# Five early units, and 20 of 46 down projections by three passes over high and low parts

## The chip, the cores and the metric

The kernel runs on 8 cores of one Trainium2 chip. Every core takes 512 of the 4096 tokens and does the same work on them, and no core waits for another. The time is the device time of the slowest core in microseconds (us).

## The reference, cut to what matters

One layer on x of shape 16 x 256 x 128: x + LRU(norm(x)) + FFN(norm(x)), all in float32.

```python
def _route(x, gate_w, gate_bias):        # sigmoid scores; 4 of 8 groups, then 8 of 64 experts; normed weights
    ...
def _mlp(x, gw, uw, dw):
    return jax.nn.silu(x @ gw.T) * (x @ uw.T) @ dw.T
expert_out = jax.vmap(lambda gw_, uw_, dw_: _mlp(x, gw_, uw_, dw_))(Wg, Wu, Wd)   # 64 experts, inner size 88
routed = jnp.einsum('eth,te->th', expert_out, rw)
shared = _mlp(x, Sg, Su, Sd)                                                     # inner size 176
# LRU: h_t = lambda * h_(t-1) + gamma * (B @ x_t), complex, along 256 steps; y = Re(C @ h) + D * x
```

## The kernel before, in words

A **unit** is 128 rows of the inner dimension (two rows of each of the 64 experts), or 88 rows for the two shared units 0 and 1. There are 46 units. Units 2 to 45 come in 11 groups of four, and the weights of one group are one transfer of 768 KB: a **block** of gate weights, one of up weights and one of down weights. Block b belongs to group b // 3 and is of kind b % 3 (0 gate, 1 up, 2 down).

For each unit TensorE (PE) makes gate and up. Each is three passes (`three_passes`, L869 to L871) over operands split into a rounded high part and a low part, the rest: high x high, low x high, high x low. ScalarE (ACT) takes the silu of gate (L542). VectorE (DVE) multiplies up by the token's routing weight (`up`, L683) and then by silu (`product`, L699), which gives the unit's hidden tile in `hid`. PE then multiplies this tile by the down weights and adds into one bank, `p_y` (`down`, L904). Down is one matmul of unsplit float32 operands, and it shows as two records in the trace.

The split of a weight block is two operations: ACT copies the high part (`block_hi`, L519), GpSimd (POOL) subtracts for the low part (`block_lo`, L419). Only gate and up blocks are split.

Each engine has its own queue, written out in order. PE's loop runs over units: gate and up of unit u, then the downs that `DOWN_TRAIL` lets go in that turn. Below, slot u is this turn of the loop, on PE or, with the same index, on another engine. ACT's loop has silu(u) first in each slot, then the block copies that `SLOT_OF` puts there, then one step of the recurrence. DVE's has up(u), a step of the recurrence, product(u). POOL's has the block subtractions and steps of the recurrence.

The routing weights are late: DVE works on them until about 19 us. Units made before that are **early** (`EARLY` = 8): ACT copies their silu and up out of PSUM (`up_out`, L547). For the first five (`PRE`) POOL multiplies silu by up (`pre_product`, L436) and DVE applies the weight (`weighted`, L690). For units 5, 6 and 7 DVE weights up (L678) and multiplies two tiles in SBUF (L699). ACT's copy of the turned weights, `weight_T` (L591), comes behind the weighting of unit 7. Gate results lie in three banks, from unit 16 on in four. A gate bank is free when its unit's hidden tile is made.

The recurrence (LRU) lies between: its drives are two three-pass products on PE (`drive`), its angles two DVE steps (`less_a`, `less_b` in slots 15 and 16, L795), its rotations POOL products (L460) with DVE sums (`rotated`, L803, slots 24, 26, 35 and 39), and its scan four DVE instructions (L811, slots 27 to 29). These DVE steps read both inputs from SBUF. The up and product steps of units from 8 on read one from PSUM.

SP's queue starts the loads. Raw weights have a ring of `RAW_RING` = 6 groups, and the load of group i waits until group i - 6 is no longer needed.

Of the kernel before, what the change touches and what calls it, by code (L numbers as in the profile page):

```python
# [55 lines left out]
def build(nc, x_tok, x_feat, small, shared_down, lru_mats, routed, out):  # L56
# [29 lines left out]
    with ctx:  # L86
# [43 lines left out]
        raw_w = sb("raw_w", [P, RAW_RING, KINDS, W])  # L130
        w_parts = [sb(f"w_{h}", [P, W_RING, 2, W], F32R) for h in ("hi", "lo")]

        up_w = sb("up_w", [P, UP_RING, T])
        hid = sb("hid", [P, RING, T])

        time_t = sb("time_t", [P, SEQ])
# [19 lines left out]
        def part(k):  # L156
# [28 lines left out]

        spare = [lru[:, 2 + k, :] for k in range(4)] + [a[:, :, :].rearrange("p s d -> p (s d)")
                                                        for a in (x_in, x_norm)]
        early_silus = [hid[:, k, :] for k in range(RING)] + [spare[0], spare[2]]
        early_ups = [early_up[:, k, :] for k in range(RING)] + [spare[1], spare[5]]

# [27 lines left out]
        w_hi_ready = sem("w_hi_ready")  # L218
        w_lo_ready = sem("w_lo_ready")

        early_ready, pre_ready = sem("early_ready"), sem("pre_ready")
        g_ready, u_ready, silu_ready, up_ready, hid_ready, y_done = (
            sem(s) for s in ("g_ready", "u_ready", "silu_ready", "up_ready", "hid_ready",
                             "y_done"))
# [36 lines left out]
        def last_unit(i):  # L261
# [4 lines left out]


        HEAD_BLOCKS = [0, 1, 3, 4, 6, 7]
# [11 lines left out]
        def wait_block_lo(eng, b):  # L280
            eng.wait_ge(w_lo_ready, BLOCK_ORDER.index(b) + 1)

        def wait_hid(eng, u):

            if u < SC:
                eng.wait_ge(pre_ready, u + 1)
            else:
                eng.wait_ge(hid_ready, u - SC + 1)

        def wait_up(eng, u):  # L290
            eng.wait_ge(up_ready, u - PRE + 1)

        def wait_place_free(eng, u):
            eng.wait_ge(y_done, u - RING + 1)

        def wait_bank_free(eng, u, bank):

            v = max((v for v in range(u) if bank in (GATE_BANK[v], UP_BANK[v])), default=None)
            if v is None:
                if banks[bank] is p_s:  # L300
                    eng.wait_ge(drive_moved, 2)
                return
            if bank == UP_BANK[v]:

                if v < EARLY:
                    eng.wait_ge(early_ready, v + 1)
                else:
                    wait_up(eng, v)
            elif v < EARLY:
                eng.wait_ge(silu_ready, v + 1)  # L310
            else:
                wait_hid(eng, v)
# [8 lines left out]
        def wait_part_free(eng, b):  # L321

            i = b // KINDS
            if i >= W_RING:
                eng.wait_ge(u_ready, last_unit(i - W_RING) + 1)

        def hid_place(u):

            if u < EARLY:
                return early_silus[u][0:rows(u), :]  # L330
            return hid[:, u % RING, :]

# [12 lines left out]
        def _(sp):  # L345
# [10 lines left out]
            for i in range(2, GROUPS):  # L356
                if i >= RAW_RING:

                    for kind in range(2):
                        wait_block_lo(sp, (i - RAW_RING) * KINDS + kind)  # L360
                    sp.wait_ge(y_done, last_unit(i - RAW_RING) + 1)
# [10 lines left out]
        def _(pool):  # L372
# [126 lines left out]
            def state_lo_im():  # L499
# [4 lines left out]
                       40: state_lo_im}  # L504
            for u in range(EARLY - 1, U - GU):
                for b in slot_blocks(u):
                    block_lo(b)
                if u in between:
                    between[u]()

        @block.scalar
        def _(act):
# [75 lines left out]
            def weight_out():  # L588

                act.wait_ge(up_ready, EARLY - PRE)  # L590
                act.activation(weight_T[:, :], p_s[:, :], ACT.Copy, scale=ROUTED_SCALE).then_inc(weight_T_ready, 1)  # L591
# [8 lines left out]
            def state_hi_im():  # L600
                state_hi(1)

            recurrence = {9: weight_out, 11: angle, 13: turns, 14: whole_turns, 23: decay_table, 18: sine, 19: cosine,
                          20: drive_tables, 38: state_hi_re, 41: state_hi_im}
            DRIVE_OUT_SLOTS = [12, 14]

# [5 lines left out]
            for u in range(U):  # L612
                silu(u)
                if u < EARLY:
                    up_out(u)
                if u in DRIVE_OUT_SLOTS:
                    drive_out(DRIVE_OUT_SLOTS.index(u))
                for b in head.get(u, []) + slot_blocks(u):
                    block_hi(b)
                if u == 6:  # L620
                    lru_hi()
# [4 lines left out]
        def _(dve):  # L626
# [43 lines left out]
            def up(u):  # L670
                if u - UP_RING >= PRE:

                    wait_hid(dve, u - UP_RING)
                if u < EARLY:

                    dve.wait_ge(weight_turned, 1)
                    dve.wait_ge(early_ready, u + 1)
                    dve.scalar_tensor_tensor(up_w[:, u % UP_RING, :], early_ups[u], ROUTED_SCALE, p_s[:, :],  # L678
                                             ALU.mult, ALU.mult).then_inc(up_ready, 1)
                else:  # L680
                    dve.wait_ge(weight_T_ready, 1)
                    dve.wait_ge(u_ready, u + 1)
                    dve.tensor_tensor(up_w[:, u % UP_RING, :], banks[UP_BANK[u]][:, :], weight_T[:, :],  # L683
                                      ALU.mult).then_inc(up_ready, 1)

            def weighted(u):

                dve.wait_ge(weight_turned, 1)
                dve.wait_ge(pre_ready, u + 1)
# [3 lines left out]
            def product(u):  # L693
                gate = early_silus[u] if u < EARLY else banks[GATE_BANK[u]][:, :]
                wait_up(dve, u)
                dve.wait_ge(silu_ready, u + 1)
                if u >= EARLY:
                    wait_place_free(dve, u)
                dve.tensor_tensor(hid_place(u), gate, up_w[:, u % UP_RING, :], ALU.mult).then_inc(hid_ready, 1)  # L699

# [71 lines left out]
            for s in range(SUB):  # L772
# [15 lines left out]
                                   w_inv.unsqueeze(2).unsqueeze(3).to_broadcast([P, SUB, E, R]), ALU.mult))  # L788

            angle, turns, less = (angles[:, k, :] for k in range(3))  # L790

# [22 lines left out]
            def carry():  # L814
# [29 lines left out]
        def _(pe):  # L844
# [50 lines left out]
            def down(u):  # L895
                first, last = u == 0, u == U - 3
                if u == 0:
                    pe.wait_ge(sdown_loaded, 16)
                if u == SC:
                    pe.wait_ge(first_down_loaded, 16)  # L900
                if u >= SC + GU and (u - SC) % GU == 0:
                    pe.wait_ge(raw_loaded[(u - SC) // GU], 16)
                wait_hid(pe, u)
                pe.matmul(p_y[:, :], full_down(u), hid_place(u), start=first, stop=last).then_inc(y_done, 1)  # L904

# [58 lines left out]

            DRIVE_BEHIND = [7, 9]

# [64 lines left out]
```

## Time and profile before

| | before |
|---|---|
| time, median of 3 runs | 127.54 us (127.24 to 127.55) |
| the profiled execution's own time | 127.0 us |
| its span on the slowest core (core 1) | 125.2 us |
| spans of the eight cores | 121.5 to 125.2 us |
| mean granted TensorE clock | 0.971 (core 1) to 1.000 (core 5) |
| PE busy on core 1 | 117.8 us (94%) |

The span runs from the first to the last instruction of a core. The profiled execution took 1.8 us more than its longest span. A matmul record overlaps the next one, so what a pass costs is read from the distance between starts. POOL and DVE records that wait for a port of the memory show the wait as part of their duration.

### The profile page before, as it was taken

What the parts mean: (1) busy time and instruction counts of PE and PEld (TensorE: products, weight loads), DVE (VectorE), ACT (ScalarE), POOL (GpSimd) and SP (SyncE); (2) the same over time, 40 slices, a digit from 0 to 9 for tenths busy, and PEclk for the clock granted to TensorE, in tenths of its full rate; (3) what the DMA queues carried; (4) which work ended last, traced back from release to release, by engine and by line L of the source; (5) the groups of instructions that cost most, each with busy time, mean ns of one, the idle gap of its engine ahead of it and who ended that gap; (6) DMA issues with size and microseconds to landing.
All of it is one profiled execution on the core that took longest, in us unless ns stands there. A gap on an engine that the chain in (4) does not pass through costs nothing.

```text
span 125.2 us, 1392 instructions; the slowest of 8 cores (121.5 to 125.2 us)
## 1 busy us (share of the span) xinstructions
PE 117.8 (94%) x424; PEld 77.3 (62%) x424; DVE 84.7 (68%) x163; ACT 51.9 (41%) x97; POOL 55.9 (45%) x62
## 2 busy tenths in 40 slices
PE   6999999997299999999999999999999999999991
PEld 2474787663265776766767667666676676766670
DVE  0756994899981446857567788996767748787522
ACT  4039999710340634363733623514424351421100
POOL 3427999999130210180299640474590650400000
PEclk9999999999756999999999999999999999999999
DMA  3999999200600034016034034000000000000002
GB/s 89 151 279 312 302 359 291 92 0 0 232 20 0 0 65 186 0 18 236 5 81 173 0 82 169 0 3 0 0 5 0 0 0 0 0 0 0 0 0 84
DMA packets 2842, 10.12 MB, mean 81 GB/s; under 512 B 315, under 2 KB 1043, under 8 KB 2835
## 3 DMA queue, kind: packets, MB, share of 16 engines
q1 hardware_dynamic: 2835, 10.04, 26.0%
q8 instruction: 3, 0.05, 0.1%
q14 instruction: 4, 0.03, 0.1%
HBM read 9.78 MB, written 0.26 MB: 80 GB/s over the span
## 4 chain that ended last, share of the span: by engine, by line
PE 71%; issue 7%; DMA 6%; ACT 5%; DVE 4%; POOL 4%; SPq 1%; DVEq 0%; POOLq 0%
PE p_y L904 27%; PE p_u L871 7%; PE p_u L870 7%; PE p_u L869 7%; DMA raw_w<-routed 6%; PE p_g L869 6%; PE p_g L871 5%; PE p_g L870 5%; POOL hid L436 4%; PE p_s L871 2%; PE p_s L870 2%; PE p_s L869 2%; ACT w_hi L519 2%; DVE up_w L678 2%; ACT hid L542 1%
## 5 line engine op out<-in xcount | busy, mean ns | idle before, releaser
L683 DVE TENSOR_TENSOR up_w<-p_u,weight_T 128x512 f32<-128x512 f32 x38 | 26.2, 689 | 25.2 <-PE p_u L871 25.2
L419 POOL TENSOR_TENSOR w_lo<-raw_w,w_hi 128x512 fp32r<-128x512 f32 x22 | 28.6, 1310 | 26.9 <-ACT w_hi L519 26.9
L904 PE MATMUL p_y<-hid,raw_w 128*128 128x512 f32 x80 | 40.5, 592 | 0.0
L542 ACT ACTIVATE p_g<-p_g 128x512 f32<-128x512 f32 x31 | 18.1, 582 | 42.2 <-PE p_g L871 42.2
L869 PE MATMUL p_g<-x_hi,w_hi 128*128 128x512 f32 x37 | 26.3, 710 | 3.2 <-DVE hid L699 3.1
L699 DVE TENSOR_TENSOR hid<-p_g,up_w 128x512 f32<-128x512 f32 x30 | 20.6, 687 | 0.8
L869 PE MATMUL p_u<-x_hi,w_hi 128*128 128x512 f32 x44 | 17.8, 405 | 0.3 <-POOL w_lo L419 0.3
L871 PE MATMUL p_u<-x_lo,w_hi 128*128 128x512 f32 x44 | 17.7, 402 | 0.0
L904 PEld LDWEIGHTS p_y<-hid,raw_w 128*128 128x128 f32 x80 | 14.9, 188 | 4.4 <-issue 1.0
L870 PE MATMUL p_u<-x_hi,w_lo 128*128 128x512 f32 x44 | 17.6, 399 | 0.0
L871 PE MATMUL p_g<-x_lo,w_hi 128*128 128x512 f32 x37 | 14.8, 399 | 0.0
L870 PE MATMUL p_g<-x_hi,w_lo 128*128 128x512 f32 x37 | 14.7, 398 | 0.0
L519 ACT CAST w_hi<-raw_w 128x512 fp32r<-128x512 f32 x22 | 13.7, 624 | 2.0 <-DMA raw_w<-routed 2.0
L869 PEld LDWEIGHTS p_g<-x_hi,w_hi 128*128 128x128 f32 x37 | 7.1, 191 | 11.6 <-issue 6.5
L870 PEld LDWEIGHTS p_g<-x_hi,w_lo 128*128 128x128 f32 x37 | 7.2, 193 | 7.0 <-issue 6.7
L869 PEld LDWEIGHTS p_u<-x_hi,w_hi 128*128 128x128 f32 x44 | 8.4, 191 | 2.5 <-POOL w_lo L419 0.7
L871 PEld LDWEIGHTS p_u<-x_lo,w_hi 128*128 128x128 f32 x44 | 8.4, 190 | 2.1
L870 PEld LDWEIGHTS p_u<-x_hi,w_lo 128*128 128x128 f32 x44 | 8.4, 191 | 1.8
L542 ACT ACTIVATE p_s<-p_s 128x512 f32<-128x512 f32 x7 | 4.1, 582 | 10.5 <-PE p_s L871 10.5
L871 PEld LDWEIGHTS p_g<-x_lo,w_hi 128*128 128x128 f32 x37 | 7.1, 191 | 1.6
L849 PE MATMUL p_y<-zeros 128*128 128x512 bf16 x14 | 5.4, 556 | 1.2 <-DVE zeros L627 1.2
L436 POOL TENSOR_TENSOR hid<-hid,early_up 128x512 f32<-128x512 f32 (+1 forms) x5 | 6.3, 1281 | 0.0
(167 smaller groups left out, 137.7 us busy)
## 6 DMA issues: line engine op xcount, KB each, us to landing
raw_w<-routed SPq DMA_DIRECT2D x10, 768.0 KB, 6.8
raw_w<-routed SPq DMA_DIRECT2D x1, 512.0 KB, 7.3
x_in<-x_tok SPq DMA_DIRECT2D x2, 128.0 KB, 2.8
raw_w<-routed SPq DMA_DIRECT2D x1, 256.0 KB, 9.1
raw_lru<-lru_mats SPq DMA_DIRECT2D x1, 256.0 KB, 9.0
x_res<-x_feat SPq DMA_DIRECT2D x1, 256.0 KB, 13.2
y_feat<-early_up SPq DMA_DIRECT2D x2, 128.0 KB, 1.8
small_in<-small SPq DMA_DIRECT2D x1, 242.0 KB, 4.7
```

Source lines behind the costliest of these rows:

```text
L419: pool.tensor_tensor(block_part(b, 1), raw_block(b), block_part(b, 0).bitcast(F32), ALU.subtract).then_inc(w_lo_ready, 1)
L436: pool.tensor_tensor(place, place, early_ups[u][0:rows(u), :], ALU.mult).then_inc(pre_ready, 1)
L519: act.copy(block_part(b, 0), raw_block(b)).then_inc(w_hi_ready, 1)
L542: act.activation(early_silus[u][0:rows(u), :] if u < EARLY else gate, gate, ACT.Silu).then_inc(silu_ready, 1)
L678: dve.scalar_tensor_tensor(up_w[:, u % UP_RING, :], early_ups[u], ROUTED_SCALE, p_s[:, :], ALU.mult, ALU.mult).then_inc(up_ready, 1)
L683: dve.tensor_tensor(up_w[:, u % UP_RING, :], banks[UP_BANK[u]][:, :], weight_T[:, :], ALU.mult).then_inc(up_ready, 1)
L699: dve.tensor_tensor(hid_place(u), gate, up_w[:, u % UP_RING, :], ALU.mult).then_inc(hid_ready, 1)
L849: pe.matmul(p_y[:, :], zeros[:, 0:P], zeros[:, :], start=True, stop=True)
L869: pe.matmul(out_, w_hi, m_hi, start=start, stop=False)
L870: pe.matmul(out_, w_lo, m_hi, start=False, stop=False)
L871: return pe.matmul(out_, w_hi, m_lo, start=False, stop=stop)
L904: pe.matmul(p_y[:, :], full_down(u), hid_place(u), start=first, stop=last).then_inc(y_done, 1)
```

## The change

`EARLY` goes from 8 to 5, and `PRE` is gone: the five early units are all multiplied on POOL and weighted on DVE, the last three of them interleaved with the first weighted ups. The blocks 6 and 7 are subtracted ahead of the fifth early product. `weight_T` is copied right after slot 6, as soon as the weights are turned. Units 5, 6 and 7 then go as all later ones.

Groups 2, 3, 5, 7 and 9 (20 units) get their down projection by three passes. Their down blocks are split as the others are, and so is each hidden tile: ACT copies the high part (`hi`), and the low part is a subtraction on POOL for 13 units (`lo`) or on DVE for 7 (`unit_lo`: 16, 22, 24, 30, 32, 38 and 40), whose hidden tile stays in the gate bank until then. The block 14 of group 4 is split as well, and nothing reads its parts. The other 26 downs stay as they were. The trail of the downs gets one unit longer from slot 15 to 39. For room in SBUF the ring of raw weights has 4 groups, not 6.

```diff
-    EARLY = 8
-    PRE = 5
+    EARLY = 5
...
-    DOWN_TRAIL = ((7, 7), (9, 6), (11, 5), (U, 4))
+    HI_TRAIL = ((16, 3), (U, 2))
+    DOWN_TRAIL = ((7, 7), (10, 6), (11, 5), (15, 4), (40, 5), (U, 4))
+    FULL_GROUPS = (0, 1, 4, 6, 8, GROUPS - 1)
...
-    RAW_RING = 6
+    RAW_RING = 4
...
-        SLOT_OF = {9: 7, 10: 8, 12: 11, 13: 12} | {
-            b: (b // KINDS - 1) * GU + b % KINDS for b in range(5 * KINDS, BLOCKS) if b % KINDS < 2}
+        SLOT_OF = {9: 7, 10: 8, 8: 9, 11: 10, 12: 12, 13: 13, 14: 15} | {
+            b: (b // KINDS - 1) * GU + b % KINDS + (b // KINDS == GROUPS - 2)
+            for b in range(5 * KINDS, BLOCKS) if b % KINDS < 2 or b // KINDS not in FULL_GROUPS}
...
+        DVE_LO = [u for u in SPLIT if u >= FOUR_GATES and u % 2 == 0]
+        POOL_LO = [u for u in SPLIT if u not in DVE_LO]
...
-            for u in range(PRE):
+            for u in range(EARLY - 1):
                 pre_product(u)
-            powers()
             for b in HEAD_BLOCKS[4:]:
                 block_lo(b)
+            pre_product(EARLY - 1)
+            powers()
...
+            def lo(u):
+                wait_hi(pool, u)
+                pool.tensor_tensor(hid_parts[1][:, u % RING, :], hid[:, u % RING, :],
+                                   hid_parts[0][:, u % RING, :].bitcast(F32), ALU.subtract).then_inc(lo_ready, 1)
...
-            for u in range(EARLY - 1, U - GU):
+            for u in range(EARLY, U - GU):
+                if u in POOL_LO:
+                    lo(u)
                 for b in slot_blocks(u):
                     block_lo(b)
...
+            def hi(u):
+                wait_hid(act, u)
+                if u - RING in SPLIT:
+                    act.wait_ge(y_done, u - RING + 1)
+                act.copy(hid_parts[0][:, u % RING, :], hid_place(u)).then_inc(hi_ready, 1)
...
+                for v in trailing(u, HI_TRAIL):
+                    if v in SPLIT:
+                        hi(v)
...
-            for u in range(SC, PRE):
-                weighted(u)
-            for u in range(PRE, U):
+            for u in range(EARLY, U):
                 up(u)
                 for f, *k in recurrence.get(u, []):
                     f(*k)
                 if u < U - 1:
                     product(u)
+                if u - EARLY + SC < EARLY:
+                    weighted(u - EARLY + SC)
+                if u - 1 in DVE_LO:
+                    unit_lo(u - 1)
...
+                if (u - SC) % GU == 0:
+                    wait_block_lo(pe, (u - SC) // GU * KINDS + 2)
+                wait_lo(pe, u)
+                moving = [h[:, u % RING, :] for h in hid_parts]
+                three_passes(p_y[:, :], unit_weights(u, 2), moving, first, last).then_inc(y_done, 1)
...
-            DRIVE_BEHIND = [7, 9]
+            DRIVE_BEHIND = [6, 8]
```

## Rows read from the trace of the kernel before

**Rows 1.** The page's first part, core 1: busy us, share of the span, instructions.
```profile
PE 117.8 (94%) x424; PEld 77.3 (62%) x424; DVE 84.7 (68%) x163; ACT 51.9 (41%) x97; POOL 55.9 (45%) x62
```

**Rows 2.** Spans and granted clock by core.
```profile
core 1: 125.2 us, clock 0.971
...
core 5: 121.5 us, clock 1.000
```

**Rows 3.** Timeline of PE, core 1: start, us, what, xcount, idle before and releaser.
```profile
22.28 0.80 PE L869 MATMUL p_g<-x_hi,w_hi 128*128 128x512 f32 x1
...
29.45 1.02 PE L904 MATMUL p_y<-hid,raw_w 128*128 128x512 f32 x2
33.53 0.79 PE L869 MATMUL p_g<-x_hi,w_hi 128*128 128x512 f32 x1 [3.06 <-DVE hid L699]
...
45.51 0.40 PE L869 MATMUL p_g<-x_hi,w_hi 128*128 128x512 f32 x1
...
46.91 1.02 PE L904 MATMUL p_y<-hid,raw_w 128*128 128x512 f32 x2
47.37 0.80 PE L869 MATMUL p_g<-x_hi,w_hi 128*128 128x512 f32 x1
48.00 0.39 PE L870 MATMUL p_g<-x_hi,w_lo 128*128 128x512 f32 x1
...
49.16 1.02 PE L904 MATMUL p_y<-hid,raw_w 128*128 128x512 f32 x2
```

**Rows 4.** Windows of core 1: length, busy us by engine, granted clock (PEclk), DMA.
```profile
34.00:46.00 12.00, 12.00 (x35) 7.55 (x35) 6.20 (x10) 4.10 (x8) 2.56 (x2) 0.77 0.05 20
46.00:60.00 14.00, 14.00 (x52) 9.46 (x51) 8.78 (x14) 6.49 (x14) 2.90 (x3) 1.00 0.34 113
```

**Rows 5.** Timeline of DVE, core 1.
```profile
20.47 0.69 DVE L690 SCALAR_TENSOR_TENSOR hid<-hid,p_s 128x512 f32<-128x512 f32 x1 [1.26 <-PE p_s L881]
...
24.27 4.78 DVE L699 TENSOR_TENSOR hid<-hid,up_w 128x512 f32<-128x512 f32 x1
...
32.06 0.69 DVE L683 TENSOR_TENSOR up_w<-p_u,weight_T 128x512 f32<-128x512 f32 x1
32.78 0.69 DVE L699 TENSOR_TENSOR hid<-p_g,up_w 128x512 f32<-128x512 f32 x1
33.39 0.68 DVE L683 TENSOR_TENSOR up_w<-p_u,weight_T 128x512 f32<-128x512 f32 x1
```

**Rows 6.** Timeline of POOL, core 1, in the same stretch.
```profile
16.59 6.26 POOL L436 TENSOR_TENSOR hid<-hid,early_up 88x512 f32<-88x512 f32 x5
22.82 0.72 POOL L405 TENSOR_TENSOR cols<-cols 128x2 f32<-128x2 f32 x1
23.51 2.53 POOL L419 TENSOR_TENSOR w_lo<-raw_w,w_hi 128x512 fp32r<-128x512 f32 x2
26.01 1.26 POOL L424 TENSOR_TENSOR lru_w_lo<-raw_lru,lru_w_hi 128x512 fp32r<-128x512 f32 x1
27.23 2.95 POOL L419 TENSOR_TENSOR w_lo<-raw_w,w_hi 128x512 fp32r<-128x512 f32 x2
```

**Rows 7.** Timeline of all engines, core 1, 68 to 71 us.
```profile
68.68 0.40 PE L869 MATMUL p_u<-x_hi,w_hi 128*128 128x512 f32 x1
68.88 0.58 ACT L542 ACTIVATE p_g<-p_g 128x512 f32<-128x512 f32 x1 [1.25 <-PE p_g L871]
...
69.37 0.61 ACT L519 CAST w_hi<-raw_w 128x512 fp32r<-128x512 f32 x1
69.38 1.02 PE L904 MATMUL p_y<-hid,raw_w 128*128 128x512 f32 x2
69.68 0.69 DVE L683 TENSOR_TENSOR up_w<-p_u,weight_T 128x512 f32<-128x512 f32 x1 [0.83 <-PE p_u L871]
...
70.06 1.29 POOL L419 TENSOR_TENSOR w_lo<-raw_w,w_hi 128x512 fp32r<-128x512 f32 x1 [0.49 <-ACT w_hi L519]
70.29 1.61 DVE L803 TENSOR_TENSOR lru<-lru 128x512 f32<-128x512 f32 x1
```

**Rows 8.** Timeline of DVE, core 2.
```profile
23.59 6.03 DVE L699 TENSOR_TENSOR hid<-hid,up_w 128x512 f32<-128x512 f32 x1
```

**Rows 9.** DMA issues between 28 and 40 us, core 1: KB, us from issue to landing.
```profile
raw_w<-routed SPq DMA_DIRECT2D x1, 768.0 KB, 4.9
```

More of the change, by code:

```diff
@@ L130, in build @@
         raw_w = sb("raw_w", [P, RAW_RING, KINDS, W])
-        w_parts = [sb(f"w_{h}", [P, W_RING, 2, W], F32R) for h in ("hi", "lo")]
+        w_parts = [sb(f"w_{h}", [P, W_RING, KINDS, W], F32R) for h in ("hi", "lo")]
         up_w = sb("up_w", [P, UP_RING, T])
         hid = sb("hid", [P, RING, T])
+        hid_parts = [sb(f"hid_{h}", [P, RING, T], F32R) for h in ("hi", "lo")]
         time_t = sb("time_t", [P, SEQ])
@@ L182, in build @@
         p_last = [p_s, banks[GATE_BANK[U - 4]]]
[L186 to L189, printed above, removed]
+        early_silus = [hid[:, k, :] for k in range(EARLY)]
+        early_ups = [early_up[:, k, :] for k in range(EARLY)]
         x_loaded = [sem(f"x_loaded{h}") for h in range(2)]
@@ L262, in last_unit @@
             return SC + GU * (i + 1) - 1
+        FULL = [u for u in range(U) if u < SC or (u - SC) // GU in FULL_GROUPS]
+        SPLIT = [u for u in range(U) if u not in FULL]
         HEAD_BLOCKS = [0, 1, 3, 4, 6, 7]
-        SLOT_OF = {9: 7, 10: 8, 12: 11, 13: 12} | {
-            b: (b // KINDS - 1) * GU + b % KINDS for b in range(5 * KINDS, BLOCKS) if b % KINDS < 2}
+        SLOT_OF = {9: 7, 10: 8, 8: 9, 11: 10, 12: 12, 13: 13, 14: 15} | {
+            b: (b // KINDS - 1) * GU + b % KINDS + (b // KINDS == GROUPS - 2)
+            for b in range(5 * KINDS, BLOCKS) if b % KINDS < 2 or b // KINDS not in FULL_GROUPS}
         LATER_BLOCKS = sorted(SLOT_OF, key=SLOT_OF.get)
         BLOCK_ORDER = HEAD_BLOCKS + LATER_BLOCKS
+        DVE_LO = [u for u in SPLIT if u >= FOUR_GATES and u % 2 == 0]
+        POOL_LO = [u for u in SPLIT if u not in DVE_LO]
         def slot_blocks(u):
@@ L281, in wait_block_lo, with wait_hi, wait_lo @@
             eng.wait_ge(w_lo_ready, BLOCK_ORDER.index(b) + 1)
+        def wait_hi(eng, u):
+            eng.wait_ge(hi_ready, SPLIT.index(u) + 1)
+        def wait_lo(eng, u):
+            if u in DVE_LO:
+                eng.wait_ge(lo_dve, DVE_LO.index(u) + 1)
+            else:
+                eng.wait_ge(lo_ready, POOL_LO.index(u) + 1)
+        HID_ORDER = [5, 2, 6, 3, 7, 4] + list(range(8, U))
         def wait_hid(eng, u):
@@ L287, in wait_hid @@
             else:
-                eng.wait_ge(hid_ready, u - SC + 1)
+                eng.wait_ge(hid_ready, HID_ORDER.index(u) + 1)
         def wait_up(eng, u):
-            eng.wait_ge(up_ready, u - PRE + 1)
+            eng.wait_ge(up_ready, u - EARLY + 1)
         def wait_place_free(eng, u):
-            eng.wait_ge(y_done, u - RING + 1)
+            v = u - RING
+            if v in FULL:
+                eng.wait_ge(y_done, v + 1)
+            else:
+                wait_lo(eng, v)
         def wait_bank_free(eng, u, bank):
@@ L330, in hid_place @@
                 return early_silus[u][0:rows(u), :]
-            return hid[:, u % RING, :]
+            return banks[GATE_BANK[u]][:, :] if u in DVE_LO else hid[:, u % RING, :]
         def by_time(a):
@@ L693, in product @@
             def product(u):
-                gate = early_silus[u] if u < EARLY else banks[GATE_BANK[u]][:, :]
                 wait_up(dve, u)
                 dve.wait_ge(silu_ready, u + 1)
-                if u >= EARLY:
+                if u >= RING and u not in DVE_LO:
                     wait_place_free(dve, u)
-                dve.tensor_tensor(hid_place(u), gate, up_w[:, u % UP_RING, :], ALU.mult).then_inc(hid_ready, 1)
+                dve.tensor_tensor(hid_place(u), banks[GATE_BANK[u]][:, :], up_w[:, u % UP_RING, :],
+                                  ALU.mult).then_inc(hid_ready, 1)
             def last_product():
@@ L896, in down @@
                 first, last = u == 0, u == U - 3
[L897 to L904, printed above, removed]
+                if u in FULL:
+                    if u == 0:
+                        pe.wait_ge(sdown_loaded, 16)
+                    if u == SC:
+                        pe.wait_ge(first_down_loaded, 16)
+                    if u >= SC + GU and (u - SC) % GU == 0:
+                        pe.wait_ge(raw_loaded[(u - SC) // GU], 16)
+                    wait_hid(pe, u)
+                    pe.matmul(p_y[:, :], full_down(u), hid_place(u), start=first, stop=last).then_inc(y_done, 1)
+                    return
+                if (u - SC) % GU == 0:
[3 more added lines that the diff above has]
+                three_passes(p_y[:, :], unit_weights(u, 2), moving, first, last).then_inc(y_done, 1)
             def last_downs():
```

47 lines of the change are left out of this document (25 added, 22 removed).

## The prediction

> **What bounds the kernel now.** I read the busy shares first: PE 94%, DVE 68%, POOL 45%, ACT 41% [rows 1]. PE sets the end. The chain of waits agrees: behind 33.5 us it stays on PE. Then the cores: spans differ by 3.7 us and follow the granted clock [rows 2]. Then PE's timeline: it has one large hole, from 30.47 to 33.53 us, 3.06 us in front of gate 11, which waits for DVE [rows 3]. Behind it core 1's clock is at 0.77 in the mean of 34 to 46 us, so part of that stretch ran at 1.2 GHz, not 2.4 [rows 4]. Core 5 had such a hole and kept 2.4 GHz. DVE's timeline names the cause of the hole: the product of unit 5 took 4.78 us [rows 5], where one with an input in PSUM takes 0.69. It reads both inputs from SBUF, and POOL was working without a break [rows 6].
>
> **Prices on PE.** From gate 14 (45.51) to the next down (46.91) are six passes: 1.40 us, 0.233 each. From down to down are 2.25 us, so a full down costs 0.85; of that 0.40 shows as the later second pass of the next gate (47.37 to 48.00) [rows 3]. Three passes of a down are 3 x 0.233 = 0.70, with no such remainder. So a slot takes 1.40 without a down, 2.10 with a split one, 2.25 with a full one, 3.10 with two full ones. 20 downs x 0.15 = **3.0 us less on PE**.
>
> **The early part.** The turned weights are there at 20.47 [rows 5]. Now ACT copies them first (0.60), DVE does up 5 (21.12) and product 5, done at 22.53. Gate 8, which started at 22.28, needs that bank: 0.30 late. Then DVE goes round in 1.33 us per unit [rows 5] plus 0.6 for each of three `weighted`: hidden tiles 6 and 7 at 24.5 and 26.4, where gates 9 and 10 want them at 24.8 and 27.1. Both lie ahead. None of these reads two inputs from SBUF, so POOL's stream can't hold them; POOL itself has four early products done at 16.59 + 4 x 1.25 = 21.6, the two blocks at 24.1, the fifth product at 25.4, `powers` (0.7) and the low part of the recurrence's weights (1.26) at 27.3 [rows 6]; the fifth tile, weighted, is wanted at 28.8, the drive at 32.8. From 22.58: 0.40 + 6 x 1.40 + 8 x 0.85 + 2 drives x 0.70 = 17.0, so gate 14 starts at 39.6 instead of 45.51: **5.9 us less**, 3.06 of it the hole, the rest the clock. The copies of up for units 5 to 7 on ACT are gone; ACT's idle time hid them, so they count nothing.
>
> Sum on PE alone: 125.2 - 5.9 - 3.0 = 116.3 us of span.
>
> **What others have to do.** Added: ACT 26 copies (20 tiles, 6 down blocks) of about 0.6; POOL 13 + 6 subtractions of 1.29 = 24.5 us; DVE 7 of 0.69. ACT (52 + 16) and DVE (85 + 5) stay under PE. POOL gets to 80 of 116 us, but in bunches. Inside a slot: silu starts 0.2 behind the gate's end, an ACT copy 0.5 behind it, POOL 0.7 behind that copy's start; DVE's up starts 0.3 behind the slot's last pass [rows 7]. So `lo` of a tile whose `hi` stands in slot u can't start before the end of gate u + 1.4; a DVE step between up and product starts at the end of gate u + 1.7.
>
> Gates start: 14 at 39.6, 15 at 41.7, 16 at 43.1, 17 at 45.2, 18 at 47.3. POOL is early until lo(10) (39.4), then: block 11, lo(11) to 43.2, lo(12) from 43.75 to 45.0, block 12 to 46.3, lo(13) 47.5, block 13 48.8, lo(14) 50.0, lo(15), block 14. Two things follow. Up 18 wants block 13 at 48.0 and gets it at 48.8. And `less_a`, with both inputs in SBUF, comes at 44.1, 0.35 behind lo(12), into a stream without a gap.
>
> **What such a step pays** is not shown at this place. From below: 70.29, 1.61 us where 0.69 is its own; it waited for the one POOL instruction under way (to 71.35), and POOL then had nothing queued [rows 7]. From above: 4.78 us on core 1, begun under the POOL instruction of 23.51 and let in after four of them (POOL's 2.95 for two holds the 0.4 that it then waited); on core 2 it was 6.03, five of them [rows 5, 6, 8]. The stream at 44 us is like the second, so I take four. The Trainium skill (SBUF — State Buffer, Who interferes with whom) says that whichever instruction issues first gets the shared pair for that whole instruction and the other fully blocks. Read as a wait for one instruction, it would give the first rival's sum; the trace's 4.78 us are more than that.
>
> With four, `less_a` runs at 48.8, product 15 is done at 49.9 and gate 18, which needs that bank, starts at 50.0: **2.7 late** (block 13 is hidden in it). `less_b` falls into POOL's gap. Downs 13 to 17 and the bank of unit 16 (DVE's low part at 53.1, wanted at 54.2) hold.
>
> Next: the scans. In_re finds POOL waiting for `hi(23)`. Slot 27's scans come at 72.9; POOL has lo(25), blocks 22, 23, 24, 25 queued, so they run from 77.8, product 27 ends at 79.8, and gate 31, wanted at 77.9, is **2.0 late**. Then each loop of DVE carries one scan more, and the bank of unit 30, let go by DVE's low part, is **0.6 late** for gate 34. In slot 35 `h_re` meets lo(33) and the blocks behind it in the same way; its product comes at the very time at which gate 39 wants it. `h_im`, the carry and the low parts of 38 and 40 add **0.7** in front of gates 42 and 44. Sum: 116.3 + 2.7 + 2.0 + 0.6 + 0.7 = **122.3 us**.
>
> Loads: with four raw places group 4's load waits for down 5 (30.0) and lands 4.9 later [rows 9], ahead of slot 12's copy at 35.8. Group 8's waits for down 21 and lands some 3 us behind slot 28's silu; ACT stands that long, the five slots of the trail cover it. I take 0; were the trail short, it would be those 3 us.
>
> The clock: the hole of 3.06 took it on core 1, the one of core 5 didn't. The cost lies between 0 and the 5.9 - 3.06 = 2.9 us of core 1. A hole of 2.7 is shorter than both; I take 0 and keep 2.9 for the range.
>
> The profiled execution lies 1.8 above its span and 0.54 under the median: 122.3 + 1.8 + 0.5 = **124.6 us**.
>
> **Rivals.**
> 1. *The port is given at the next boundary.* For it: 1.61. Against: 4.78. `less_a` waits 0.9. Left are up 18 on block 13 (0.9), up 22 on block 16 (0.25) and, as POOL still runs late with the scans, gates 32 and 34 (1.4): 116.3 + 2.5 = 118.8, a time of **121.1**. The rule of the Trainium skill quoted above, read strictly, is this rival.
> 2. *The port is held until POOL's stream has a gap* (the other side). For it: 6.03 on core 2. `less_a` then runs when lo(15) waits for its own tile, at 50.0: gate 18 is 1.2 later still. In slot 35 `h_re` comes at 94.4 behind lo(33) with blocks 27 to 31 and two rotations queued, to 104.1; product 35 at 105.5, gate 39 wanted at 100.5: 5.0. 122.3 + 6.2 = 128.5, a time of **130.8**. It decides once the stalls past 116.3 exceed 8.9 us.
> 3. *As forecast, and the first hole takes the clock*: up to 122.3 + 2.9 = 125.2 of span, a time of up to **127.5**, no change.
> 4. *The stream breaks by chance where it matters*, or ACT's waits open gaps: as rival 1, down to 120.
>
> **How the numbers follow.** Forecast 0.28 (own range 123.2 to 126), rival 3 0.16, rivals 1 and 4 together 0.38 as two ways to nearly one time but by unlike mechanisms (0.22 and 0.16), rival 2 0.18, its smaller forms included. A measurement tells 0.3%, 0.4 us, from no change. The range, 120.2 to 128.0, leaves out most of rival 2 and the faster edge. Faster: 0.28 + 0.38 + half of rival 3 = 0.74. Same: 0.07. Slower: 0.19.
>
> **What would show it.** Right: no hole ahead of gate 11, and gate 14 near 39.6; p_y passes 0.23 apart; L795 of some 4 to 5 us near 44 and a PE wait ahead of gate 18, released by DVE's L699 line; a long L811 near 73. L795 of 0.4 to 1.4 us is rival 1. A long L803 near 94 with PE waiting behind is rival 2. A granted clock below 1 past 50 us is rival 3. The forecast is wrong if POOL's order lets DVE in, if a load holds ACT long enough to reach PE, or if gate 14 isn't early.

## The result, and the profile after

| | before | after |
|---|---|---|
| median of the runs beside each other | 127.39 us (125.99 to 127.55, 4 runs) | 120.13 us (119.88 to 120.25, 4 runs) |
| longest span of the profiled execution | 125.2 us | 118.1 us |
| mean granted clock, core by core | 0.971 to 1.000 | 0.999 to 1.000 |

The changed kernel is faster: the ratio is 0.9455, with a 95% interval of 0.937 to 0.954. The forecast was 124.6 us, and the range began at 120.2, just above the measured median of 120.13. The profiled execution took 119.88 us, again 1.8 more than its longest span. In some executions, whatever the kernel, a die runs at a lower clock and the time is longer; medians and ratios leave those out.

The page's first part of the changed kernel, core 2, stands against [rows 1]: PE is busy for 5.4 us less in a span that is 7.1 shorter, and POOL has 25 us more.

```profile
PE 112.4 (95%) x444; PEld 79.3 (67%) x444; DVE 86.9 (74%) x170; ACT 63.6 (54%) x120; POOL 81.3 (69%) x81
```

Spans and clock of the changed kernel, against [rows 2]. They lie within 1.4 us of each other, and no core lost its clock.

```profile
core 1: 118.0 us, clock 1.000
core 2: 118.1 us, clock 1.000
...
core 7: 116.7 us, clock 1.000
```

PE's timeline of the changed kernel, core 2 (start, us, what, xcount, idle before and releaser), against [rows 3]:

```profile
22.41 0.51 PE L914 MATMUL p_g<-x_hi,w_hi 128*128 128x512 f32 x1
22.76 0.39 PE L915 MATMUL p_g<-x_hi,w_lo 128*128 128x512 f32 x1
...
38.28 1.02 PE L950 MATMUL p_y<-hid,raw_w 128*128 128x512 f32 x2
38.74 0.80 PE L914 MATMUL p_g<-x_hi,w_hi 128*128 128x512 f32 x1
39.37 0.39 PE L915 MATMUL p_g<-x_hi,w_lo 128*128 128x512 f32 x1
...
40.53 0.40 PE L914 MATMUL p_y<-hid_hi,w_hi 128*128 128x512 f32 x1
40.77 0.39 PE L915 MATMUL p_y<-hid_hi,w_lo 128*128 128x512 f32 x1
40.99 0.40 PE L916 MATMUL p_y<-hid_lo,w_hi 128*128 128x512 f32 x1
41.23 0.40 PE L914 MATMUL p_g<-x_hi,w_hi 128*128 128x512 f32 x1
41.46 0.40 PE L915 MATMUL p_g<-x_hi,w_lo 128*128 128x512 f32 x1
...
47.28 0.40 PE L916 MATMUL p_g<-x_lo,w_hi 128*128 128x512 f32 x1
48.86 0.50 PE L914 MATMUL p_u<-x_hi,w_hi 128*128 128x512 f32 x1 [1.18 <-POOL w_lo L446]
49.20 0.39 PE L915 MATMUL p_u<-x_hi,w_lo 128*128 128x512 f32 x1
...
91.96 0.40 PE L916 MATMUL p_g<-x_lo,w_hi 128*128 128x512 f32 x1
92.86 0.50 PE L914 MATMUL p_u<-x_hi,w_hi 128*128 128x512 f32 x1 [0.51 <-POOL w_lo L446]
```

The hole ahead of gate 11 is gone. Gate 14 (38.74) starts 6.8 us earlier than on core 1 before. But it now comes behind a full down, whose remainder of 0.40 shows in its second pass (39.37), and before it came behind a drive and had none. PE's timeline of the kernel before, core 1, second pass of gate 14:

```profile
45.75 0.39 PE L870 MATMUL p_g<-x_hi,w_lo 128*128 128x512 f32 x1
```

From second pass to second pass the gain is 6.4 us. A split down is three passes 0.23 apart, and the gate behind it has its second pass 0.23 later, not 0.63. PE then waits at two places. Between 47.28 and 48.86 lie 1.58 us where 0.233 is a pass: up 18 waits 1.35 us for block 13. Between 91.96 and 92.86 up 38 waits 0.67 for block 28. Up 22 waits 0.1. Behind each wait the second pass comes 0.34 later, not 0.23, which adds 0.1 three times. Together they are 2.4 us. No gate waits for a bank: not 18, 31, 34, 39, 42 or 44.

DVE's timeline of the changed kernel, core 2. The lines with L838, L854 and L846 are the steps with both inputs in SBUF, that is `less_a`, `less_b`, the scans and `h_re`:

```profile
42.93 0.69 DVE L720 TENSOR_TENSOR up_w<-p_u,weight_T 128x512 f32<-128x512 f32 x1 [0.68 <-PE p_u L916]
43.54 1.35 DVE L838 SCALAR_TENSOR_TENSOR angles<-angles 128x256 f32<-128x256 f32 x1
...
46.02 0.41 DVE L838 SCALAR_TENSOR_TENSOR angles<-angles 128x256 f32<-128x256 f32 x1
...
70.94 2.53 DVE L854 TENSOR_TENSOR_SCAN lru<-decay,lru 128x256 f32<-128x256 f32 x2
...
76.34 1.79 DVE L854 TENSOR_TENSOR_SCAN lru<-decay,lru 128x256 f32<-128x256 f32 x1
...
87.54 1.62 DVE L846 TENSOR_TENSOR lru<-lru 128x512 f32<-128x512 f32 x1
```

POOL's timeline beside the first of them:

```profile
43.31 1.30 POOL L479 TENSOR_TENSOR hid_lo<-hid,hid_hi 128x512 fp32r<-128x512 f32 x1 [0.53 <-ACT hid_hi L588]
44.56 1.50 POOL L446 TENSOR_TENSOR w_lo<-raw_w,w_hi 128x512 fp32r<-128x512 f32 x1
46.02 1.56 POOL L479 TENSOR_TENSOR hid_lo<-hid,hid_hi 128x512 fp32r<-128x512 f32 x1
47.55 1.26 POOL L446 TENSOR_TENSOR w_lo<-raw_w,w_hi 128x512 fp32r<-128x512 f32 x1
```

This is the reading that decides the case. `less_a` began at 43.54 under lo(12) and ended at 44.89. Lo(12) ended at 44.56, and block 12 starts at once, so the stream has no gap. Yet `less_a` was let in there: block 12 shows 1.50 us instead of 1.26, the time for which it waited in turn. The step took 1.35 us in all and did not wait for four instructions as in [rows 5, 6]. On the eight cores it took 1.34 to 1.36 us, where product 5 of the kernel before took 4.76 to 6.03. The scans and `h_re` were let in at the next boundary too.

ACT stands behind the loads for 5.7 us in all (the last number of this group of the page). There are three waits, of 1.2 us at the start of the kernel, 2.7 and 1.8, and PE doesn't notice the last two:

```profile
L554 ACT CAST w_hi<-raw_w 128x512 fp32r<-128x512 f32 x28 | 17.4, 620 | 5.7 <-DMA raw_w<-routed 5.7
```

### The profile page after: what moved, and what is told of

Its sections match the earlier page's. It is cut to its first block, busy times and chain, and to the rows that moved or that the text cites. A ratio compares the mean times of both kernels' runs of the same rounds, so it can differ in the third digit from the quotient of the medians.

```text
span 118.1 us, 1499 instructions; the slowest of 8 cores (116.7 to 118.1 us)
## 1 busy us (share of the span) xinstructions
PE 112.4 (95%) x444; PEld 79.3 (67%) x444; DVE 86.9 (74%) x170; ACT 63.6 (54%) x120; POOL 81.3 (69%) x81
## 4 chain that ended last, share of the span: by engine, by line
PE 78%; POOL 11%; issue 4%; DMA 3%; DVE 1%; ACT 1%; SPq 0%; POOLq 0%; DVEq 0%
PE p_y L950 17%; PE p_u L914 8%; PE p_u L916 8%; PE p_u L915 7%; PE p_g L916 6%; PE p_g L915 6%; PE p_g L914 6%; POOL w_lo L446 5%; POOL hid_lo L479 4%; PE p_y L914 3%; PE p_y L916 3%; DMA x_in<-x_tok 3%; PE p_y L915 3%; PE p_s L914 2%; PE p_s L916 2%
## 5 line engine op out<-in xcount | busy, mean ns | idle before, releaser
L446 POOL TENSOR_TENSOR w_lo<-raw_w,w_hi 128x512 fp32r<-128x512 f32 x28 | 37.3, 1349 | 1.7 <-ACT w_hi L554 1.7
L720 DVE TENSOR_TENSOR up_w<-p_u,weight_T 128x512 f32<-128x512 f32 x41 | 28.0, 684 | 14.2 <-PE p_u L916 12.2
L479 POOL TENSOR_TENSOR hid_lo<-hid,hid_hi 128x512 fp32r<-128x512 f32 x13 | 17.1, 1318 | 18.4 <-ACT hid_hi L588 18.4
L950 PE MATMUL p_y<-hid,raw_w 128*128 128x512 f32 x44 | 22.1, 592 | 0.0
L554 ACT CAST w_hi<-raw_w 128x512 fp32r<-128x512 f32 x28 | 17.4, 620 | 5.7 <-DMA raw_w<-routed 5.7
L914 PE MATMUL p_g<-x_hi,w_hi 128*128 128x512 f32 x37 | 20.3, 548 | 0.0
L735 DVE TENSOR_TENSOR hid<-p_g,up_w 128x512 f32<-128x512 f32 x26 | 17.9, 688 | 1.3 <-DVE up_w L720 0.5
L950 PEld LDWEIGHTS p_y<-hid,raw_w 128*128 128x128 f32 x44 | 8.2, 188 | 2.7 <-issue 1.0
L914 PE MATMUL p_y<-hid_hi,w_hi 128*128 128x512 f32 x20 | 8.0, 400 | 0.0
L916 PE MATMUL p_y<-hid_lo,w_hi 128*128 128x512 f32 x20 | 7.9, 393 | 0.0
```

The source lines that it names most:

```text
L446: pool.tensor_tensor(block_part(b, 1), raw_block(b), block_part(b, 0).bitcast(F32), ALU.subtract).then_inc(w_lo_ready, 1)
L479: pool.tensor_tensor(hid_parts[1][:, u % RING, :], hid[:, u % RING, :], hid_parts[0][:, u % RING, :].bitcast(F32), ALU.subtract).then_inc( ...
L554: act.copy(block_part(b, 0), raw_block(b)).then_inc(w_hi_ready, 1)
L735: dve.tensor_tensor(hid_place(u), banks[GATE_BANK[u]][:, :], up_w[:, u % UP_RING, :], ALU.mult).then_inc(hid_ready, 1)
L914: pe.matmul(out_, w_hi, m_hi, start=start, stop=False)
L916: return pe.matmul(out_, w_hi, m_lo, start=False, stop=stop)
```

## The experiments

Thirteen kernels were run. Two questions are behind them: which part of the change is worth what, and why DVE pays four instructions of POOL in one place and one in another. Ratios are to the kernel before on the same chip, with 95% intervals.

### 1. The early part alone

From the changed kernel:

```diff
-    FULL_GROUPS = (0, 1, 4, 6, 8, GROUPS - 1)
+    FULL_GROUPS = tuple(range(GROUPS))
-        SLOT_OF = {9: 7, 10: 8, 8: 9, 11: 10, 12: 12, 13: 13, 14: 15} | {
+        SLOT_OF = {9: 7, 10: 8, 12: 12, 13: 13} | {
```

> The changed kernel with all 46 downs as full float32 matmuls: the early part of the change alone. Removed against the changed kernel are the split down blocks, the high and low parts of the hidden tiles and the wait for them. By the prediction's terms gate 14 starts 5.9 us earlier than before, the clock stays at 2.4 GHz and no low part delays PE, so the span is 125.2 - 5.9 = 119.3 us and the time about 121.1 to 121.6 us. Rival: the split downs are worth more or less than 3.0 us less the 2.2 us of PE waits that the changed kernel shows, so that this one is not about 0.8 to 1.2 us above the changed kernel (120.1).

Measured: 121.01 us (120.77 to 121.16), ratio 0.955 (0.950 to 0.960), longest span 119.0, clock 0.998 to 1.000. PE has no wait behind gate 14, which starts at 38.90. So the early part gives 125.2 - 119.0 = 6.2 us of span, and the 20 split downs give the last 0.9. The first was worked out as 5.9, and 6.4 was read between the second passes of gate 14. The second should be 3.0 less on PE, less the 2.4 of waits, which is 0.6. The longest spans of one kernel differ by up to 0.4 between executions, so no more can be read from these differences.

### 2 and 3. Is it the moment at which the step begins?

From the kernel before, up 5 done twice, so that product 5 is issued 0.6 us later:

```diff
+                    if u == PRE:
+                        dve.scalar_tensor_tensor(lru[:, 0, :], early_ups[u], ROUTED_SCALE, p_s[:, :], ALU.mult,
+                                                 ALU.mult)
```

> The kernel before, with the weighting of unit 5's up done twice (first into a place nobody reads), so that the product of unit 5, which took 4.78 us, is issued 0.6 us later: 0.1 us into a POOL instruction, not 0.76. Theory 'queue': it waits for all POOL instructions already lined up, whenever it comes; it is then let in at the same date as before, takes about 4.2 us, and the time stays at 127.4. Theory 'phase': what decides is how far the POOL instruction under way has got; at 0.1 us it gets the port at the next boundary, takes about 1.1 + 0.7 = 1.9 us and ends 2.3 us earlier, the hole of 3.06 us shrinks to about 0.8, and the time falls by 2.3 to 5 us.

From the changed kernel, the same in slots 15, 35 and 39:

```diff
+                if u in (15, 35, 39):
+                    dve.tensor_tensor(early_up[:, 5, 0:512], banks[UP_BANK[u]][:, 0:512], weight_T[:, 0:512], ALU.mult)
```

> The changed kernel with the weighting of up done twice in slots 15, 35 and 39, so that less_a, h_re and h_im are issued 0.6 us later, less_a and h_re about 0.85 us into the POOL instruction under way, not 0.2. Theory 'phase': they now miss the boundaries that they got, less_a takes 4 us or more, gate 18 waits for DVE 2 us or more, h_re likewise, and the time is 122 to 126. Theory 'queue of lined up instructions': POOL's line is as long as in the changed kernel, so they are let in at the same boundary as there, take 0.6 us less each, and the time stays at 120.1.

Measured: 126.52 us, ratio 0.999 (0.995 to 1.003), and 120.0 us, ratio 0.947 (0.941 to 0.953). Product 5 is still held. It took 4.17 us on core 2, where the later start takes 0.6 off the wait, and 5.47 on core 0, where the step loses one boundary more. In the other kernel `less_a` took 0.75 to 0.77 us on all cores, so it got in at the same boundary as in the changed kernel. One line from DVE's timeline of each kernel:

```profile
24.45 4.17 DVE L702 TENSOR_TENSOR hid<-hid,up_w 128x512 f32<-128x512 f32 x1
```

```profile
44.00 0.76 DVE L840 SCALAR_TENSOR_TENSOR angles<-angles 128x256 f32<-128x256 f32 x1
```

The moment within POOL's instruction doesn't decide it.

### 4 and 8. The waits of up 18 and up 38 taken away

From the changed kernel, the subtractions of blocks 11, 12, 13, 27 and 28 moved earlier in POOL's queue, the copies of 12 and 13 one slot earlier on ACT, and block 14, which nothing reads, dropped:

```diff
-        SLOT_OF = {9: 7, 10: 8, 8: 9, 11: 10, 12: 12, 13: 13, 14: 15} | {
+        SLOT_OF = {9: 7, 10: 8, 8: 9, 11: 10, 12: 11, 13: 12} | {
...
+            POOL_SLOT = {11: 9, 12: 9, 13: 9, 27: 32, 28: 32}
...
-                for b in slot_blocks(u):
+                for b in [b for b in LATER_BLOCKS if POOL_SLOT.get(b, SLOT_OF[b]) == u]:
```

> The changed kernel with POOL's order mended: the unused split of block 14 dropped, blocks 12 and 13 subtracted in POOL's idle time ahead of lo(10), blocks 27 and 28 ahead of lo(33). If the PE waits of 1.35 us ahead of up 18 and of 0.67 us ahead of up 38 are what POOL's order costs, both vanish and the time is 118.0 to 118.3 us. Rival: the waits only move, as lo(12) to lo(15) or the load of group 4 now come last, and the time is 119.5 to 120.5.

Measured: 118.55 us (118.35 to 119.02), ratio 0.937 (0.930 to 0.943). Both waits are gone. A new one is there on four of the cores, because `gamma`'s steps stand behind block 13 and lo(10) behind them. On core 7 there are 1.26 us between two starts where 0.233 is a pass, so 1.03 of wait:

```profile
40.08 0.40 PE L917 MATMUL p_u<-x_lo,w_hi 128*128 128x512 f32 x1
41.34 0.47 PE L915 MATMUL p_y<-hid_hi,w_hi 128*128 128x512 f32 x1 [0.86 <-POOL hid_lo L479]
```

The second kernel also does `gamma` ahead of block 12:

```diff
+                    if b == 12:
+                        gamma()
                     block_lo(b)
-                if u in between:
+                if u in between and u != 9:
```

> The kernel with POOL's order mended, and gamma's three small steps put ahead of block 12, where POOL is idle, not behind block 13, where they kept lo(10) back. If that was all of the PE wait of 1.0 us ahead of down 10, it goes, and the time is 117.4 to 117.8 against 118.55. Rival: lo(10) is still late behind block 13, which waits for the load of group 4, and 0.5 us or more of the wait stays.

Measured: 117.83 us (117.28 to 118.47), ratio 0.929 (0.922 to 0.937); PE waits for no engine behind 30 us. It is the fastest kernel here, about 2 us faster than the changed one. Its interval overlaps that of the first reordering, so what `gamma` alone gives is not told apart. The spans are 115.0 to 116.6 us, and 118.1 less the 2.4 of waits is 115.7.

### 5. Does the hold alone make the hole and the loss of clock?

From the kernel before, with its eight early units: POOL waits for two hidden tiles, so that DVE finds a gap.

```diff
-            for b in HEAD_BLOCKS[4:]:
-                block_lo(b)
+            block_lo(6)
+            wait_hid(pool, 5)
+            block_lo(7)
+            wait_hid(pool, 7)
             lru_lo()
```

> The kernel before, with eight early units, all downs full, and two waits put into POOL's queue: block 7 waits for the hidden tile of unit 5, the low part of the recurrence's weights for that of unit 7. POOL then has nothing to run while DVE's three products with two SBUF inputs want the port. If the port's hold alone made the hole, product 5 takes 0.7 to 1.3 us, the hole of 3.06 us ahead of gate 11 and the slow clock are gone, and the time is 121.0 to 121.6, that of the early part alone, with EARLY still at 8. Rival: eight early units are too many by themselves (DVE late with the weights), a hole of 1 us or more is left, and the time is 123 to 126.

Measured: 120.7 us (120.46 to 121.11), ratio 0.952 (0.945 to 0.959), clock 0.998 to 1.000, spans 117.9 to 118.9. DVE's products 5 and 6, core 2:

```profile
23.61 1.06 DVE L701 TENSOR_TENSOR hid<-hid,up_w 128x512 f32<-128x512 f32 x1
...
25.30 1.28 DVE L701 TENSOR_TENSOR lru<-lru,up_w 128x512 f32<-128x512 f32 x1
```

Two waits give what the whole early part gives (ratio 0.952 here, 0.955 in experiment 1). So the hold was the cause of the hole and of the lost clock, and nothing that the other parts of the early part add can be seen beside it.

### 6 and 7. The product, or the place?

A probe of 64 columns, both inputs in SBUF, ahead of product 5 of the kernel before:

```diff
+                if u == PRE:
+                    dve.tensor_tensor(lru[:, 0, 0:64], x_T[:, 0:64], x_T[:, 64:128], ALU.mult)
```

> The kernel before, with a short DVE product (64 columns, both inputs in SBUF, on other tiles, result unused) issued right ahead of the product of unit 5. Theory 'place': what holds it is POOL's stream at that date, so the probe is held 3 to 4 us itself and the product of unit 5 goes right behind it. Theory 'tiles': it hangs on the product's own size or tiles, so the probe gets in at the next boundary (under 1.3 us) and the product is still held for 3 us or more.

Such probes at the end of DVE's slots in the changed kernel:

```diff
+                if u < 10 or 12 <= u < 21:
+                    dve.tensor_tensor(early_up[:, 5, 0:64], x_T[:, 0:64], x_T[:, 64:128], ALU.mult)
```

> The changed kernel with the same short probe at the end of DVE's slots 5 to 9 (23 to 30 us, while POOL works through early products, blocks 6 and 7, the recurrence's weights and blocks 9, 10 and 8) and 12 to 20 (36 to 56 us). Theory 'history': in the stretch in which POOL has run without a pause since 14 us a probe is held for several POOL instructions (3 us or more), in the later stretch for one at most. Theory 'luck': the holds show no such difference between the stretches. Its time says little, as the probes hold DVE up.

Measured: 127.67 and 127.88 us, one execution each. The first kernel, DVE and then POOL on core 2:

```profile
23.19 4.43 DVE L696 TENSOR_TENSOR lru<-x_T 128x64 f32<-128x64 f32 x1
27.54 1.79 DVE L701 TENSOR_TENSOR hid<-hid,up_w 128x512 f32<-128x512 f32 x1
```

```profile
22.51 2.56 POOL L419 TENSOR_TENSOR w_lo<-raw_w,w_hi 128x512 fp32r<-128x512 f32 x2
25.01 1.29 POOL L424 TENSOR_TENSOR lru_w_lo<-raw_lru,lru_w_hi 128x512 fp32r<-128x512 f32 x1
26.24 2.54 POOL L419 TENSOR_TENSOR w_lo<-raw_w,w_hi 128x512 fp32r<-128x512 f32 x2
```

A step of 0.22 us is held for 4.43 us on the same stretch of POOL, and let in at the same boundary, between blocks 9 and 10. Neither the product's tiles nor its size matter.

The second kernel, DVE and then POOL on core 0:

```profile
22.78 1.18 DVE L877 TENSOR_TENSOR early_up<-x_T 128x64 f32<-128x64 f32 x1
...
25.80 5.01 DVE L877 TENSOR_TENSOR early_up<-x_T 128x64 f32<-128x64 f32 x1
```

```profile
21.34 2.53 POOL L446 TENSOR_TENSOR w_lo<-raw_w,w_hi 128x512 fp32r<-128x512 f32 x2
23.82 1.29 POOL L463 TENSOR_TENSOR hid<-hid,early_up 128x512 f32<-128x512 f32 x1
25.06 0.74 POOL L432 TENSOR_TENSOR cols<-cols 128x2 f32<-128x2 f32 x1
25.75 1.31 POOL L451 TENSOR_TENSOR lru_w_lo<-raw_lru,lru_w_hi 128x512 fp32r<-128x512 f32 x1
27.00 3.72 POOL L446 TENSOR_TENSOR w_lo<-raw_w,w_hi 128x512 fp32r<-128x512 f32 x3
```

The first probe is let in at the next boundary (23.8), though POOL's row had no gap. The second lost every boundary until the stream ended (30.7); PE then stood 4.42 us for the hidden tile, and the mean clocks of the cores fell to between 0.973 and 0.986. The probes from 42 us on took 0.2 to 1.3 us. So the long hold also exists in the changed kernel, in the same stretch; no step of that kernel with two SBUF inputs comes there. The theory that a long unbroken stream decides it doesn't explain the first probe.

### 9, 10 and 11. A second wait on POOL's instructions

The later subtractions wait on more than one semaphore. A wait that was met long before was added to the held stretch: in the kernel before for blocks 6, 7, 9, 10 and the recurrence's weights, then for block 7 alone, then in the probe kernel for blocks 8, 9, 10 and the weights. The first of them:

```diff
+                if b in (6, 7, 9, 10):
+                    pool.wait_ge(small_loaded, 16)
...
+                pool.wait_ge(small_loaded, 16)
                 pool.tensor_tensor(lru_w[1][:, :, :], raw_lru[:, :, :], lru_w[0][:, :, :].bitcast(F32),
```

> The kernel before, with a second wait, on a semaphore that is full since 7 us, put on five POOL instructions: blocks 6, 7, 9 and 10 and the low part of the recurrence's weights. Nothing ever waits on it. Theory 'gap': POOL keeps the port over a boundary when its next instruction carries one wait, already met, and lets DVE in when it carries two, which takes its queue a step more; then the product of unit 5 gets in at the next boundary, takes 1.1 to 1.4 us, not 4.78, the hole ahead of gate 11 shrinks to under 1 us and the time is 121 to 124. Theory 'date': the waits make no difference, it is what POOL and DVE do at that date; the product takes 4.8 us and the time stays at 126.8.

> The kernel before, with the second wait on block 7 alone. Theory 'gap': the product of unit 5, issued under block 6, gets in ahead of block 7 (1.2 us, not 4.78), and the product of unit 6, issued under block 7 or behind it, meets instructions with one wait each and is held in its place, for 2 to 4 us. Theory 'date': product 5 takes 4.8 us as before.

> The changed kernel with the short probes, and a second wait, long met, on the low part of the recurrence's weights and on blocks 9, 10 and 8. There the probe behind slot 6, issued under the recurrence's weights, was held 5.01 us, over three boundaries with one-wait instructions behind them. Theory 'gap': it now takes 1.5 us at most, and the others stay under 1.4. Theory 'date': 5.0 us again.

Measured: ratio 1.000 (0.996 to 1.005) for the first, and 127.16 and 127.84 us in one execution each of the others. Product 5 took 4.77 us in both kernels on core 2 (6.0 on three other cores of the first and on one of the second), the probe 5.00. The second wait opens no gap for DVE.

### 12. The `powers` step

It stands directly ahead of the stream that holds DVE. Here it comes just before `gamma`:

```diff
-            powers()
...
+                if u == 9:
+                    powers()
```

> The kernel before, with POOL's small power step (L405, two elements in each partition) moved from ahead of block 6 to just ahead of gamma, behind block 10. In all runs so far the boundaries that DVE lost lie between this step and gamma's, and a probe ahead of it got in at once. Theory 'power step': what POOL ran there changes how it holds the port; then the product of unit 5 gets in at the next boundary, takes 1.1 to 2 us, the hole ahead of gate 11 shrinks to under 1 us and the time is 121 to 124. Theory 'not that': it takes 4.8 us and the time stays at 126.8.

Measured: 125.1 us, ratio 0.984 (0.973 to 0.996), so a gain of 0.4 to 2.7%. Product 5 took 4.09 us on seven cores, still let in between blocks 9 and 10, and 5.40 on core 3. From DVE's timeline of core 2:

```profile
23.60 4.09 DVE L700 TENSOR_TENSOR hid<-hid,up_w 128x512 f32<-128x512 f32 x1
```

The stream runs 0.7 us earlier, so the hole is 2.37 to 2.42 us on those seven cores, where the kernel before had 2.93 to 3.08 on its eight. The clock then fell on half of the cores:

```profile
core 0: 123.3 us, clock 0.985
...
core 2: 121.0 us, clock 1.000
```

### 13. The disputed cost by itself

Behind the last sum of the changed kernel, ten sections of POOL's subtractions or products in an unbroken row, with DVE's probes spread over them. They differ in POOL's waits (none, one, two), its tiles (blocks, low parts of hidden tiles, products in place, the tiles of the head), in ACT and PE at work or idle, and in one the probe comes only after ten other DVE steps.

```diff
+                for n in fillers:
+                    for _ in range(n):
...
+                        dve.tensor_tensor(early_up[:, 4, :], p_y[:, :], x_T[:, :], ALU.mult).then_inc(dve_step, 1)
...
+                    dve.tensor_tensor(early_up[:, 5, 0:64], x_T[:, 0:64], x_T[:, 64:128], ALU.mult).then_inc(
+                        dve_step, 1)
```

> The changed kernel, and behind its last sum, when every engine is idle, ten short sections (its time is longer by them and says nothing). In each, POOL runs 12 subtractions of 128x512 back to back (6 in the one with hidden tiles, 5 in the one with the very tiles of blocks 6, 7, 9, 10 and the recurrence's weights), and DVE, among products with one input in PSUM, issues short probes with both inputs in SBUF. The sections differ in one thing each: no wait on POOL's instructions, one long met, two; ACT busy; PE busy; both; a late first probe, behind ten products; products in place. Theory 'next boundary': each probe waits for the one POOL instruction under way, 0.2 to 1.4 us, in all sections; then the hold of 4 to 5 us in the kernel before comes from something that none of them has. Theory 'POOL keeps it': in sections with waits long met, or with ACT or PE busy, probes are held 2.5 us and more.

Measured: no probe of any section took more than 0.99 us on any core. The first section, and the late probe, from DVE's timeline of core 4:

```profile
119.19 0.96 DVE L944 TENSOR_TENSOR early_up<-x_T 128x64 f32<-128x64 f32 x1
...
209.22 0.39 DVE L944 TENSOR_TENSOR early_up<-x_T 128x64 f32<-128x64 f32 x1
```

POOL's row without a pause, in the same section:

```profile
117.58 13.49 POOL L562 TENSOR_TENSOR w_lo<-raw_w,w_hi 128x512 fp32r<-128x512 f32 x11
```

Every probe got in at the next boundary. None of the things varied here brings the long hold back. Two limits: most probes came at nearly the same moment of a POOL instruction, as they took 0.79 to 0.81 or 0.95 to 0.99 us each. And each stood behind a `tensor_tensor`. Every step that was held over several boundaries stood behind a `scalar_tensor_tensor` that reads `p_s`. That alone doesn't make the hold, as the first probe of experiment 7 stood behind one too and got in. No kernel here tests it by itself.

## Why the prediction was wrong, by its own steps

- **Prices on PE: right.** Split downs cost three passes 0.23 apart and leave nothing for the next gate.
- **The early part: right in kind, 0.5 us short.** Product 5 was done at 22.36 and gate 8 started at 22.41, worked out as 22.53 and 22.58. Gate 14 came at 38.74, not 39.6. Of these 0.9, 0.2 is the start of gate 8. The rest is the 0.40 that a full down leaves behind, counted in two places. Ahead of gate 8 the sum took 0.40, and 0.12 stands (22.41 to 22.76): 0.3. For the last down before gate 14 the 0.40 falls behind that gate's start (39.37): 0.4, which is only paid a pass later and is no gain.
- **The clock: right.** It stayed at 2.4 GHz. Experiment 5 shows that the hold alone had made the hole and taken the clock.
- **The step that failed is what `less_a` pays: "the stream at 44 us is like the second, so I take four".** It paid 1.35 us, which is one boundary, as in [rows 7]. Both of the places from which the price was taken are true. The choice between them went by one likeness, a stream without a gap, and that likeness isn't what decides: the stream at 44 us had none either and let DVE in. The rule of the Trainium skill (SBUF — State Buffer, Who interferes with whom) that the forecast set aside, read as a wait for the instruction under way, is borne out by this 1.35 us and by the 0.39 to 0.99 of experiment 13. It is not borne out by the 4.78 us of [rows 5] or the 4.43 and 5.01 of experiments 6 and 7.
- **What hung on it.** The 2.7 ahead of gate 18, 2.0 ahead of gate 31, 0.6 ahead of gate 34 and 0.7 ahead of gates 42 and 44 were 6.0 us, and none came. In their place came 2.4: up 18 on block 13, which the forecast had seen at 0.9 and hidden in the 2.7 (1.35, as gate 18 stood earlier while block 13 came at 48.8 as worked out); up 38 on block 28, which it had not seen (0.67); up 22 on block 16 (0.1); and 0.3 of slower restarts.
- **The sum, mended.** 116.3 - 0.5 + 2.4 = 118.2 us of span; measured 118.1. From the profiled execution to the median were 0.25 us, not the 0.5 that the forecast added.
- **The rivals.** Rival 1 is what happened, by its mechanism: 118.8 of span forecast, 118.1 measured. Its 1.4 for gates 32 and 34 did not come, the early part gave 0.5 more, and 1.3 of the waits were not in it, so two errors nearly cancel in its time. Why gates 32 and 34 did not wait is not worked out. Rival 2, a port held until a gap, is false for all of the steps that this kernel has there. Rival 3 had no hole to lose the clock in: PE's longest wait in the stretch was the 1.35 us of up 18. Rival 4, a stream that breaks by chance, is not needed: POOL had stood 0.53 us ahead of lo(12), but `less_a` got in at a boundary without a gap. **The range** reached 0.9 below rival 1's time and ended 0.07 us above the median, too little room for terms that were off by 1.9 one way and 1.3 the other. With the forecast's own 2.3 from span to median, 118.1 would have given 120.4, inside the range: that the median fell outside is a matter of 0.3 us, and that `less_a` and the scans did not wait as forecast is not.
- **The loads: right for PE.** ACT stood 2.7 us for one, where some 3 were worked out, and 1.8 for a later one that was not, and PE stood for neither.

**What stays open** is why a DVE step with two SBUF inputs lost three or four boundaries between about 23 and 31 us, and nowhere else. The runs speak against each of these by itself: the moment within POOL's instruction, the step's tiles and size, a second wait, the `powers` step, and, in the place where experiment 13 put them, POOL's tiles, its waits, in-place products, ACT's and PE's load, and ten steps ahead of the probe. What all holds share is the stretch: the subtractions of blocks 6 to 10 and of the recurrence's weights. A cause in that stretch that no later stream has was not found. The kind of the DVE step ahead, described with experiment 13, is one that is left.

## What to carry to other kernels

When two rows of one trace price the same wait four times apart, and nothing shows what tells them apart, forecast both and let the range reach past each sum by the error of its terms. Before taking a GpSimd-port hold into a sum, look at all steps with two SBUF inputs that met a busy GpSimd, not at the two extremes. In the kernel before there were two more beside the 1.61 us of [rows 7], in DVE's timeline of core 1, with 0.68 of their own:

```profile
79.39 1.50 DVE L811 TENSOR_TENSOR_SCAN lru<-decay,lru 128x256 f32<-128x256 f32 x1
...
81.98 1.14 DVE L811 TENSOR_TENSOR_SCAN lru<-decay,lru 128x256 f32<-128x256 f32 x1
```

Like the row of [rows 7], both waited for the one GpSimd instruction under way, and GpSimd had nothing queued behind it. So they could not settle the choice, but they were the better guide. A held DVE step that opens a hole on TensorE is worth a wait on GpSimd: two of them gave 5% here, as much as the rebuilding of the early part.

## What was not expected of the hardware

- A DVE instruction of 0.22 us took 4.43 and 5.01 us beside a row of 1.25 us GpSimd instructions, and at other times at most 1.3 us beside the same kind of row.
- The hold ends at a boundary: 4.17 and 5.47 us for the same step on two cores are 1.3 apart, which is one GpSimd instruction.
- A hole of 2.41 us on TensorE went with a full clock on core 2 and one of 2.42 with 0.985 on core 0. In the same execution core 3 kept 1.000 through one of 2.93, and in the kernel before core 5 did through one of 3.03 us. The length of the hole alone doesn't decide it.
- The first pass behind a wait of TensorE starts 0.34 us before the next (48.86 to 49.20), where 0.23 is usual.
